# A third pair of row tiles on seven block products, and the loads of x, constants and splits moved to make room for it

## The chip, the cores and the metric

One core of one Trainium2 chip runs the whole kernel as one program on five engines: TensorE (PE), VectorE (DVE), ScalarE (ACT), GpSimd (POOL) and the DMA-issuing SyncE (SP). The metric is the device time of one execution in microseconds; lower is better. Before: 63.87 us, median of three runs (63.62 to 64.38).

## The reference

`x` is 8 tiles of 128 rows by 512 columns; each tile has its own low-rank adapter (rank 16), chosen by `itok`.

```python
c   = x @ W + (x @ A[itok]) @ Bm[itok]                     # a LoRA layer, rank 16 per tile
res = c @ W_base.T + b_base                                # the base of the second layer
prob = softmax(c @ W_gate.T)                               # 8 experts, top 2, renormalised
hw  = (c @ A_expert) * route_w                             # 8 experts x rank 16 = 128 columns
out = x + res + hw @ B_expert
```

## The kernel before, in words

The two weight matrices are first folded into one matrix C (512 by 648): 8 gate columns, 128 expert columns H, 512 output columns. Every fp32 matrix is split into a high and a low part (`hi` by a rounding copy on ACT, `lo = raw - hi` on DVE), and each product is three matmuls (`product`, lines 806 to 809). So a block costs PE three matmuls per 128 rows of contraction.

The fold runs until 18.6 us, then the product of the adapters' B part with the fold (`lb`, lines 1018 to 1024, needs the adapters' loads), then the row tiles in pairs q = 0 to 3 (tiles 2q and 2q + 1). PE follows an order written out by hand (lines 1026 to 1080). For a tile, `Left` is x times gate, H and half of the output columns plus the adapter's A columns (408 columns, four chunks of contraction), `Right` the other 256 output columns. `T1(q)` transposes the small `x @ A` rows, which DVE has split (`split_xa`); ACT copies them out (`copy_xa_t`); `Lora_left(q)` and `Lora_right(q)` add the adapter. DVE's `gate(t)` picks the top 2 and scales H, with two sigmoids on ACT (`prob_top`); `T2(t)` transposes the result `hw`, which ACT and DVE split (`split_hw`); `Delta(t)` multiplies it by the experts' B and closes the tile.

Pairs in `SEVEN`, (2, 3) before, use a scheme of seven block products, M1 to M7, instead of eight for a pair's 2 by 2 blocks. M5, M4, M3, M2 take the place of the two `Left` with as many matmuls; M1, M7, M6 (18 matmuls of 256 columns) take the place of the two `Right` (24). The scheme pays with sums on other engines: `sum_x` and `sum_x_inner` (sums of x blocks, POOL), `split_la_pair` (adapter columns, POOL), `split_xd` (split of the x sums, ACT and DVE), sums of C blocks (`x3`, `x4`, `cs`, DVE) with their splits, copies of M5, M4 and a right block out of PSUM on ACT (`copy_m5`, `copy_m4`, `copy_right_a`), and `sum_z`, `sum_e`, `seed_u` or `sum_u1`, which combine them.

Each engine runs its list in order and waits on semaphores. SP loads W, x of tiles 0 and 1, the experts' B and the bias, waits for all eight adapter loads (`lora_loaded`, line 280) and only then loads x of tiles 2 to 7. POOL reads the eight adapter numbers into registers (line 325), issues the adapter loads on its own DMA queue (line 328), and then makes the constants (lines 330 to 342).

Of the kernel before, what the change touches and what calls it, by code (L numbers as in the profile page):

```python
# [5 lines left out]
F32 = mybir.dt.float32  # L6
F32R = mybir.dt.float32r
# [19 lines left out]
SEVEN = (2, 3)  # L27
# [15 lines left out]
def adaln_ffn_kernel(nc, x_t, itok, fold_in, lora, ffn_b, bias, out):  # L43
    ctx = ExitStack()
    with ctx:
# [12 lines left out]
        bias_raw = sb("bias_raw", [1, D])  # L58
# [12 lines left out]
        bias_hi = sb("bias_hi", [1, D], F32R)  # L71
        bias_lo = sb("bias_lo", [1, D], F32R)
# [25 lines left out]
        hw_lo = sb("hw_lo", [P, 2, P], F32R)  # L98
        la_diff = sb("la_diff", [P, 2, 2, R])
# [25 lines left out]
        x_mix = [part(x_flat, 2 * k * D, 3, 2 * P) for k in range(2)]  # L125
# [87 lines left out]
        def xd(x, q):  # L213

            return quarters(x, SEVEN.index(q))[:, 0:3]

        def xd_chunk(x, q, which, c):
            return xd(x, q)[:, which, c * P:(c + 1) * P]

        def xd_free(q):  # L220
            return 2 * SEVEN.index(q) + 1

# [42 lines left out]
        def sync_program(sp):  # L265
# [58 lines left out]
        def gpsimd_program(pool):  # L324
            _, adapters = nc.values_load_multi_w_load_instructions(  # L325
                itok[0:1, :], engines=[mybir.EngineType.Pool], min_val=0, max_val=NA - 1)
            for b in range(NT):
                pool.dma_start(lora_raw[:, b, :], lora[bass.ds(adapters[b], 1), :, :].rearrange("a p c -> (a p) c")).then_inc(lora_loaded, DMA)  # L328

            nc.gpsimd.memset(ident[:], 0.0).then_inc(ident_zero, 1)  # L330
# [24 lines left out]
            def sum_x(q):  # L355
# [3 lines left out]
                pool.wait_ge(x_lo_done, 2 * k + 2)  # L359
# [9 lines left out]
            def split_la_pair(q):  # L369
# [7 lines left out]
                pool.wait_ge(left_done, 2 * SEVEN[0] - 1 + q % 2)  # L377
# [11 lines left out]

            def sum_u2(q):  # L390
# [8 lines left out]
            split_la(1)  # L399
            sum_x(2)  # L400
            sum_x_inner(2)
            split_la(2)
            sum_x(3)
            split_la(3)
            split_la_pair(2)
            sum_x_inner(3)
            split_la_pair(3)
            sum_u2(3)

        def scalar_program(act):  # L410
# [17 lines left out]

            split_x(0)
            split_x(1)  # L430
            act.wait_ge(bias_loaded, DMA)
            nc.scalar.copy(bias_hi[:], bias_raw[:]).then_inc(bias_hi_done, 1)
# [3 lines left out]
            act.wait_ge(ffn_b_loaded, DMA)  # L436
            nc.scalar.copy(ffn_b_hi[:], ffn_b_raw[:]).then_inc(ffn_b_hi_done, 1)
# [22 lines left out]
            split_x(2)  # L460
# [4 lines left out]
            split_x(3)  # L465

            def split_x_outer(q):
                nc.scalar.copy(quarters(x_hi, q)[:, 0:4:3], quarters(x_raw, q)[:, 0:4:3]).then_inc(x_hi_done, 1)

            def split_x_inner(q):  # L470
                act.wait_ge(x_summed[SEVEN.index(q)], 1)
                nc.scalar.copy(quarters(x_hi, q)[:, 1:3], quarters(x_raw, q)[:, 1:3]).then_inc(x_hi_done, 1)

            def split_xd(q):
                act.wait_ge(x_mixed[SEVEN.index(q)], 3)
                act.wait_ge(lg_done, xd_free(q))
                nc.scalar.copy(xd(x_hi, q), x_mix[SEVEN.index(q)]).then_inc(xd_hi_done, 1)

            def split_cs(which, n):
                act.wait_ge(cs_summed, n)  # L480
                nc.scalar.copy(cs_hi[:, which], cs_raw[which]).then_inc(cs_hi_done, 1)
# [3 lines left out]
            act.wait_ge(x_loaded[4], DMA)  # L485
            act.wait_ge(x_loaded[5], DMA)
# [4 lines left out]
            nc.scalar.mul(c_hi[:, X3, :, A_GH], c_hi[:, X4, :, GH_COLS].bitcast(F32), -1.0).then_inc(x3_gh_done, 1)  # L491

# [41 lines left out]
            split_x_inner(2)  # L534
            prob_top(0)
            prob_top(1)
            act.wait_ge(x4_lo_done, 1)
            nc.scalar.mul(c_lo[:, X3, :, A_GH], c_lo[:, X4, :, GH_COLS].bitcast(F32), -1.0).then_inc(x3_gh_done, 1)
            split_hw(0)
            split_cs(SUM1, 2)  # L540
            split_hw(1)
            split_xd(2)

            copy_xa_t(1)
            act.wait_ge(x3_lo_done, 1)
# [9 lines left out]
            split_cs(SUM7, 4)  # L555
            split_cs(SUM6, 1)
            copy_right_a(2)
            split_hw(3)
            act.wait_ge(x_loaded[6], DMA)
            act.wait_ge(x_loaded[7], DMA)  # L560
            split_x_outer(3)
            split_x_inner(3)

# [28 lines left out]
        def vector_program(dve):  # L592
# [27 lines left out]
            dve.wait_ge(ffn_b_hi_done, 1)  # L620
            lo(ffn_b_lo[:], ffn_b_raw[:], ffn_b_hi[:], ffn_b_lo_done)
# [21 lines left out]
            split_x(2)  # L643
# [11 lines left out]
            split_x(3)  # L655
# [24 lines left out]

            def sum_e(q):
                k = SEVEN.index(q)
                dve.wait_ge(m5_copied, k + 1)
                dve.wait_ge(m4_copied, k + 1)
                nc.vector.tensor_tensor(mix(q)[:, 0], mix(q)[:, 0], mix(q)[:, 1], ALU.subtract).then_inc(e_done, 1)
# [70 lines left out]
            split_x_outer(2)  # L756

            gate(0)
            gate(1)
            split_x_inner(2)  # L760
# [4 lines left out]
            split_cs(SUM1, 1)  # L765
# [3 lines left out]
            sum_e(2)  # L769
            split_cs(SUM7, 2)  # L770
# [11 lines left out]
            split_cs(SUM6, 3)  # L782
            split_hw(4)
            seed_u(2)
            sum_e(3)
# [19 lines left out]
        def tensor_program(pe):  # L805
# [54 lines left out]
            def M5(q):  # L860
                pe.wait_ge(x_lo_done, 2 * q + 2)
                pe.wait_ge(la_lo_done, 2 * q + 2)
                pe.wait_ge(yl_done, 2 * q - 3)
                if q == SEVEN[0]:
                    pe.wait_ge(cr_lo_done, 2)
                    pe.wait_ge(x5_hi_gh_moved, DMA)
                    pe.wait_ge(x5_lo_gh_moved, DMA)
                seven_left(2 * q, 2, X5, q, True).then_inc(m5_done, 1)

            def M4(q):  # L870
                pe.wait_ge(yl_done, 2 * q - 2)
                if q == SEVEN[0]:
                    pe.wait_ge(x4_lo_done, 1)
# [249 lines left out]
```

## Time and profile before

| what | value |
|---|---|
| runs | 64.38, 63.87, 63.62 us; median 63.87 |
| profiled execution | 64.03 us, span 62.8 us |
| busy: PE, DVE, ACT, POOL | 59.0, 47.6, 35.8, 23.6 us |
| TensorE clock granted | 1.0 of full speed |

The profiled execution is one run; its span is the time from the first to the last instruction, and the other 1.2 us lie around it. An engine's busy time counts its instructions alone, not its DMA issues. Start times below are microseconds from the start of the span. Successive matmuls overlap, so a matmul's cost to PE is the distance between two starts, not its length.

### The profile page before, as it was taken

How to read it: one execution, taken by the hardware profiler on the slowest of the kernel's cores; microseconds unless marked ns; L12 is line 12 of the kernel's file. 1: busy time of each engine (PE TensorE's matmuls, PEld its weight loads, DVE VectorE, ACT ScalarE, POOL GpSimd, SP SyncE). 2: the span in 40 equal slices, each digit the busy share in tenths (PEclk: the TensorE clock that was granted, in tenths of full speed). 3: DMA queues.
4: the chain of work that ended last, by engine and by line, in shares of the span. 5: the costliest groups of instructions: out<-in, count | busy, mean ns of one | idle time of the engine just before them, and what ended most of it. 6: DMA issues, size and time to landing. Idle time of an engine off the chain costs nothing.

```text
span 62.8 us, 1315 instructions
## 1 busy us (share of the span) xinstructions
PE 59.0 (94%) x406; PEld 57.6 (92%) x406; DVE 47.6 (76%) x138; ACT 35.8 (57%) x91; POOL 23.6 (38%) x46
## 2 busy tenths in 40 slices
PE   4989999999999999999999899999999999999950
PEld 4979999999999999999999699979999999999930
DVE  0958698974799999999868648797966595988530
ACT  1751879636399776075353369958167544177420
POOL 1000699899810399899119970000000000000400
DMA  0799999900999105333323241281003500004436
GB/s 0 231 307 332 343 385 411 333 18 16 306 261 381 57 7 158 77 71 61 71 58 78 58 83 35 56 286 74 0 0 149 185 10 0 0 0 167 167 129 205
DMA packets 5528, 8.74 MB, mean 139 GB/s; under 512 B 1009, under 2 KB 2065, under 8 KB 5522
## 3 DMA queue, kind: packets, MB, share of 16 engines
q1 hardware_dynamic: 4978, 7.88, 39.6%
q0 software_dynamic: 256, 0.52, 2.3%
q10 hardware_dynamic: 288, 0.27, 1.3%
q8 instruction: 3, 0.05, 0.4%
q14 instruction: 3, 0.02, 0.1%
HBM read 5.26 MB, written 2.10 MB: 117 GB/s over the span
## 4 chain that ended last, share of the span: by engine, by line
PE 36%; DVE 19%; issue 14%; ACT 11%; POOLq 8%; DMA 6%; POOL 1%; DVEq 0%; ACTq 0%
PE bank L807 11%; PE bank L809 10%; PE bank L808 10%; POOLq L325 8%; DMA lora_raw<-lora 6%; DVE c_lo L596 4%; DVE x_lo L596 2%; PE bank L933 2%; PE bank L950 2%; DVE w_raw L657 2%; ACT top_prob L503 2%; ACT c_hi L451 2%; POOL lora_raw L328 1%; DVE bw_lo L596 1%; ACT w_raw L441 1%
## 5 line engine op out<-in xcount | busy, mean ns | idle before, releaser
L807 PE MATMUL bank<-c_hi,x_hi 128*128 128x408 f32 (+1 forms) x40 | 13.6, 339 | 0.0
L808 PE MATMUL bank<-c_lo,x_hi 128*128 128x408 f32 (+1 forms) x40 | 13.4, 334 | 0.0
L809 PE MATMUL bank<-c_hi,x_lo 128*128 128x408 f32 (+1 forms) x40 | 13.4, 334 | 0.0
L395 POOL TENSOR_TENSOR x_raw<-x_raw 128x256 f32<-128x256 f32 x1 | 0.7, 737 | 21.2 <-DVE x_raw L702 21.2
L596 DVE TENSOR_TENSOR x_lo<-x_raw,x_hi 128x512 fp32r<-128x512 f32 (+1 forms) x10 | 8.0, 824 | 0.0
L807 PEld LDWEIGHTS bank<-c_hi,x_hi 128*128 128x128 f32 x40 | 7.5, 188 | 0.1
L808 PEld LDWEIGHTS bank<-c_lo,x_hi 128*128 128x128 f32 x40 | 7.5, 188 | 0.0
L809 PEld LDWEIGHTS bank<-c_hi,x_lo 128*128 128x128 f32 x40 | 7.5, 188 | 0.0
L503 ACT ACTIVATE top_prob<-top_val 128x1 f32<-128x1 f32 x16 | 3.8, 287 | 6.2 <-DVE top_val L735 6.0
L328 POOL DMA_DIRECT2D lora_raw<-lora x8 | 4.4, 554 | 6.5 <-issue 6.3
L807 PE MATMUL bank<-ffn_b_hi,hw_hi 128*128 128x256 f32 x16 | 4.8, 298 | 0.0
L809 PE MATMUL bank<-ffn_b_hi,hw_lo 128*128 128x256 f32 x16 | 4.5, 281 | 0.0
L808 PE MATMUL bank<-ffn_b_lo,hw_hi 128*128 128x256 f32 x16 | 4.5, 280 | 0.0
L416 ACT CAST wt_hi<-w_raw 128x512 fp32r<-128x512 f32 x4 | 2.5, 620 | 2.8 <-DMA w_raw<-fold_in 2.7
L510 ACT CAST hw_hi<-bank 128x128 fp32r<-128x128 f32 x8 | 2.1, 265 | 3.1 <-PE bank L950 3.1
L596 DVE TENSOR_TENSOR hw_lo<-bank,hw_hi 128x128 fp32r<-128x128 f32 x8 | 2.3, 289 | 2.0 <-ACT hw_hi L510 2.0
L807 PE MATMUL bank<-cs_hi,x_hi 128*128 128x256 f32 x12 | 3.7, 310 | 0.0
L514 ACT COPY w_raw<-bank 128x256 f32<-128x256 f32 x8 | 2.9, 379 | 1.3 <-PE bank L809 1.2
L975 PE MATMUL bank<-const-bfloat16-1.0 128*128 128x128 bf16 x24 | 2.7, 309 | 0.9 <-PEq L1116 0.9
L596 DVE TENSOR_TENSOR wg_lo<-w_raw,wg_hi 128x648 fp32r<-128x648 f32 (+2 forms) x5 | 3.4, 697 | 0.2
L596 DVE TENSOR_TENSOR wt_lo<-w_raw,wt_hi 128x512 fp32r<-128x512 f32 x4 | 2.8, 691 | 1.0 <-ACT wt_hi L416 0.8
L809 PE MATMUL bank<-cs_hi,x_lo 128*128 128x256 f32 x12 | 3.4, 282 | 0.0
(137 smaller groups left out, 185.0 us busy)
## 6 DMA issues: line engine op xcount, KB each, us to landing
x_raw<-x_t SPq DMA_DIRECT2D x8, 256.0 KB, 4.9
out<-w_raw SPq DMA_DIRECT2D x7, 256.0 KB, 2.0
w_raw<-fold_in SPq DMA_DIRECT2D x4, 256.0 KB, 4.8
w_raw<-fold_in SPq DMA_DIRECT2D x3, 324.0 KB, 4.9
bw_rows<-bw_hi SPq DMA_DIRECT2D x16, 40.5 KB, 2.1
lora_raw<-lora POOLq DMA_DIRECT2D x8, 64.0 KB, 3.7
bw_rows<-bw_lo SPq DMA_DIRECT2D x8, 40.5 KB, 2.0
ffn_b_raw<-ffn_b SPq DMA_DIRECT2D x1, 256.0 KB, 6.6
```

What stands on the lines that cost most here:

```text
L325: _, adapters = nc.values_load_multi_w_load_instructions(itok[0:1, :], engines=[mybir.EngineType.Pool], min_val=0, max_val=NA - 1)
L328: pool.dma_start(lora_raw[:, b, :], lora[bass.ds(adapters[b], 1), :, :].rearrange("a p c -> (a p) c")).then_inc(lora_loaded, DMA)
L416: nc.scalar.copy(wt_hi[:, m, :], raw_wt(m)).then_inc(w_hi_done, 1)
L451: nc.scalar.copy(cl_hi[:, i, LORA_LEFT], bank[i][:, 0:LEFT]).then_inc(cl_hi_done, 1)
L503: nc.scalar.activation(top_prob[:, t % 2, n:n + 1], top_val[:, t % 2, 1 - n:2 - n], ACT.Sigmoid, bias=top_val[:, t % 2, n:n + 1], scale=-1 ...
L510: nc.scalar.copy(hw_hi[:, t % 2, :], t2_bank[:, 0:P]).then_inc(hw_hi_done, 1)
L514: nc.scalar.copy(y_out[:, t, y_of_left_bank(t)], left(t)[:, in_left_bank(t)]).then_inc(yl_done, 1)
L596: nc.vector.tensor_tensor(out, raw, hi.bitcast(F32), ALU.subtract).then_inc(done, 1)
L807: nc.tensor.matmul(out, a_hi, b_hi, start=first, stop=False, skip_group_check=True)
L808: nc.tensor.matmul(out, a_hi, b_lo, start=False, stop=False, skip_group_check=True)
L809: return nc.tensor.matmul(out, a_lo, b_hi, start=False, stop=last, skip_group_check=True)
L975: nc.tensor.matmul(bwr_bank[:, 0:P], ones, ones, start=True, stop=True)
```

## The change

`SEVEN` becomes (1, 2, 3), so tiles 2 and 3 also go through the seven products. Around that:

- SP no longer waits for the adapters: it issues the bias, x of tiles 2 to 5, the experts' B and x of tiles 6 and 7 right behind x of tiles 0 and 1.
- POOL makes four of its constants ahead of the adapter numbers, takes over the split of the bias and all `sum_e`, and sums x for pairs 1, 2 and 3 in one row before `split_la_pair`.
- The outer blocks of x of pair 1 are split ahead of the adapters' split on ACT and DVE, in the place of the bias.
- The split of the experts' B moves from behind the adapters' split to after the x4 split on ACT and behind `gate(1)` on DVE.
- On DVE `split_x_inner(2)` and the split of the first C sum move ahead of `gate(0)`. On ACT `split_xd(2)` moves to directly ahead of `copy_xa_t(2)`.
- The x sums of pairs 2 and 3 get a buffer of their own, `x_mix_later`; the bias is loaded into a corner of it.

```diff
-SEVEN = (2, 3)
+SEVEN = (1, 2, 3)
...
             load_x(0)
             load_x(1)
+            sp.dma_start(bias_raw, bias.rearrange("o (h n) -> (o h) n", h=2)).then_inc(bias_loaded, DMA)
+            for t in range(2, 6):
+                load_x(t)
             sp.dma_start(ffn_b_raw[:], ffn_b).then_inc(ffn_b_loaded, DMA)
-            sp.dma_start(bias_raw[:], bias).then_inc(bias_loaded, DMA)
-
-            sp.wait_ge(lora_loaded, NT * DMA)
-            for t in range(2, NT):
+            for t in range(6, NT):
                 load_x(t)
...
+            nc.gpsimd.memset(ident[:], 0.0).then_inc(ident_zero, 1)
+            nc.gpsimd.iota(expert_id[:], pattern=[[1, E]], base=0, channel_multiplier=0,
+                           allow_small_or_imprecise_dtypes=True).then_inc(const_ready, 1)
+            nc.gpsimd.memset(xa_rows[:], 0.0).then_inc(const_ready, 1)
+            nc.gpsimd.memset(bw_rows[:, 1].bitcast(F32), 0.0).then_inc(odd_zeros, 1)
+
             _, adapters = nc.values_load_multi_w_load_instructions(
...
             split_la(1)
+            sum_x(1)
+            sum_x_inner(1)
             sum_x(2)
             sum_x_inner(2)
-            split_la(2)
             sum_x(3)
-            split_la(3)
+            sum_x_inner(3)
+            split_la_pair(1)
             split_la_pair(2)
-            sum_x_inner(3)
+            sum_e(1)
             split_la_pair(3)
+            sum_e(2)
+            sum_e(3)
             sum_u2(3)
...
             Lora_right(0, (0, 1))
-            Left(2, ALL)
+            M5(1)
+            M4(1)
             T2(0)
-            Left(3, ALL)
+            M3(1)
+            M2(1)
             T2(1)
...
             M4(2)
+            M1(1)
             T2(2)
             M3(2)
             M2(2)
             T2(3)
 
-            Right(2, ALL)
+            M7(1)
             T1(2)
-            Right(3, ALL)
+            M6(1, (0, 1))
             Lora_left(2)
```

SP's queue before, from the last of W to the first of the bias rows (L280, a wait, stands ahead of the six loads of x):

```order
L270 DMA w_raw<-fold_in 128x512
L273 DMA x_raw<-x_t 128x512 x2
L277 DMA ffn_b_raw<-ffn_b 128x512
L278 DMA bias_raw<-bias 1x512
L273 DMA x_raw<-x_t 128x512 x6
L296 DMA bw_rows<-bias_hi 1x4x256 x2
```

The same place in the changed kernel:

```order
L268 DMA w_raw<-fold_in 128x512
L271 DMA x_raw<-x_t 128x512 x2
L275 DMA x_mix_later<-bias 2x256
L271 DMA x_raw<-x_t 128x512 x4
L278 DMA ffn_b_raw<-ffn_b 128x512
L271 DMA x_raw<-x_t 128x512 x2
L294 DMA bw_rows<-bias_hi 1x4x256 x2
```

All eight loads of x now stand in a row with no wait between them, with the bias and the experts' B among them.

DVE before, from the split of tile 1's `x @ A` to the first instructions of `gate(0)` (L735 on; `x_lo` is the outer split of pair 2):

```order
L722 TENSOR_TENSOR xa_rows<-bank1,xa_rows 128x16
L596 TENSOR_TENSOR c_lo<-w_raw,c_hi 128x2x256
L596 TENSOR_TENSOR c_lo<-w_raw,c_hi 128x2x392
L596 TENSOR_TENSOR x_lo<-x_raw,x_hi 128x2x256
L735 MAX top_val<-bank0 128x8
L737 MAX_INDEX top_idx<-top_val,bank0 128x8
```

The same place in the changed kernel (`gate(0)` begins with L740):

```order
L727 TENSOR_TENSOR xa_rows<-bank1,xa_rows 128x16
L611 TENSOR_TENSOR c_lo<-w_raw,c_hi 128x2x256
L611 TENSOR_TENSOR c_lo<-w_raw,c_hi 128x2x392
L611 TENSOR_TENSOR x_lo<-x_raw,x_hi 128x2x256
L611 TENSOR_TENSOR x_lo<-x_raw,x_hi 128x512
L611 TENSOR_TENSOR cs_lo<-w_raw,cs_hi 128x512
L740 MAX top_val<-bank0 128x8
```

Two more splits, the inner half of pair 2 and the first C sum, stand ahead of `gate(0)`.

ACT before, from `copy_m4(2)` to `copy_xa_t(2)` (`bank6` holds T2, `bank3` T1; L510 is `split_hw`):

```order
L527 COPY x_raw<-bank1 128x256
L510 CAST hw_hi<-bank6 128x128
L481 CAST cs_hi<-w_raw 128x512 x2
L531 COPY x_raw<-bank0 128x256
L510 CAST hw_hi<-bank6 128x128
L468 CAST x_hi<-x_raw 128x2x256
L472 CAST x_hi<-x_raw 128x512
L497 CAST xa_t<-bank3 114x128
```

The same place in the changed kernel:

```order
L542 COPY x_raw<-bank1 128x256
L525 CAST hw_hi<-bank6 128x128
L546 COPY x_raw<-bank0 128x256
L525 CAST hw_hi<-bank6 128x128
L445 CAST x_hi<-x_raw 128x2x256
L456 CAST x_hi<-x_raw 128x512
L464 CAST x_hi<-x_mix_later 128x768
L512 CAST xa_t<-bank3 114x128
```

Two C-sum splits have left this place for an earlier one, and `split_xd(2)` (768 columns) now stands between the second `hw_hi` and `xa_t`.

## Rows read from the trace of the kernel before

**Rows 1.** Page, part 1: busy time, share of the span, instructions.
```profile
PE 59.0 (94%) x406; PEld 57.6 (92%) x406; DVE 47.6 (76%) x138; ACT 35.8 (57%) x91; POOL 23.6 (38%) x46
```

**Rows 2.** Chain that ended last, in order of time: start, us, what.
```profile
10.93 3.67 DMA lora_raw<-lora
14.62 0.72 ACT lb_hi L435 x2
...
16.50 0.30 DVE bank L631
```

**Rows 3.** Timeline of PE, 30 to 46 us: start, us, line, tiles [idle before].
```profile
30.18 0.35 PE L807 MATMUL bank<-c_hi,x_hi 128*128 128x408 f32 x1
...
32.41 0.27 PE L950 MATMUL bank<-ident,hw 128*128 128x128 f32 x1
...
35.17 0.30 PE L950 MATMUL bank<-ident,hw 128*128 128x128 f32 x1 [0.25 <-DVE hw_lo L596]
...
36.16 0.39 PE L807 MATMUL bank<-ffn_b_hi,hw_hi 128*128 128x256 f32 x1
...
36.97 0.52 PE L933 MATMUL bank<-bw_rows,xa_t 114*128 114x392 f32 x2
...
42.19 0.30 PE L950 MATMUL bank<-ident,hw 128*128 128x128 f32 x1
...
42.69 0.29 PE L807 MATMUL bank<-cr_hi,x_hi 128*128 128x256 f32 x1
42.81 0.28 PE L808 MATMUL bank<-cr_lo,x_hi 128*128 128x256 f32 x1
...
45.29 0.52 PE L933 MATMUL bank<-bw_rows,xa_t 114*128 114x392 f32 x2
```

**Rows 4.** Adapter loads on POOL, the window of the first of eight.
```profile
L328 POOL DMA_DIRECT2D lora_raw<-lora x1: 687/687/687, 6.8 to 6.8; - x1
...
DMA to landing us min/median/max: 4.7/4.7/4.7
```

**Rows 5.** DMA queues, 7.5 to 10.5 us: packets; then queue, packets, MB, share.
```profile
DMA packets 610, 1.17 MB, mean 389 GB/s; under 512 B 72, under 2 KB 72, under 8 KB 610
...
q1 hardware_dynamic: 610, 1.17, 103.7%
```

**Rows 6.** Timeline of SP's queue: start, us, DMA issues.
```profile
6.33 0.35 SPq L278 DMA_DIRECT2D bias_raw<-bias  x1
14.62 2.72 SPq L273 DMA_DIRECT2D x_raw<-x_t  x6
```

**Rows 7.** Timeline of POOL, 13 us: the largest constant.
```profile
13.19 2.26 POOL L342 MEMSET bw_rows<- 128x2592 f32 x1
```

**Rows 8.** Timeline of DVE, 15 to 37 us.
```profile
15.06 0.76 DVE L596 TENSOR_TENSOR lb_lo<-lora_raw,lb_hi 128x256 fp32r<-128x256 f32 x2 [0.89 <-ACT lb_hi L435]
...
24.45 1.24 DVE L596 TENSOR_TENSOR x_lo<-x_raw,x_hi 128x512 fp32r<-128x512 f32 x1
...
30.53 0.16 DVE L735 MAX8 top_val<-bank 128x8 f32<-128x8 f32 x1
...
33.74 0.78 DVE L596 TENSOR_TENSOR x_lo<-x_raw,x_hi 128x512 fp32r<-128x512 f32 x1
...
36.02 0.68 DVE L596 TENSOR_TENSOR cs_lo<-w_raw,cs_hi 128x512 fp32r<-128x512 f32 x1
```

**Rows 9.** Timeline of ACT, 35 to 45 us.
```profile
35.67 0.84 ACT L477 CAST x_hi<-x_raw 128x768 fp32r<-128x768 f32 x1
...
41.88 0.37 ACT L531 COPY x_raw<-bank 128x256 f32<-128x256 f32 x1 [0.55 <-DVE xa_rows L722]
42.53 0.27 ACT L510 CAST hw_hi<-bank 128x128 fp32r<-128x128 f32 x1 [0.27 <-PE bank L950]
42.69 0.62 ACT L468 CAST x_hi<-x_raw 128x512 fp32r<-128x512 f32 x1
...
44.08 0.27 ACT L497 CAST xa_t<-bank 114x128 fp32r<-114x128 f32 x1 [0.24 <-PE bank L919]
```

More of the change, by code:

```diff
@@ L124, in adaln_ffn_kernel @@
         cs_raw = [part(w_flat, at * D, 2, HALF) for at in (NT, 6, 7)]
-        x_mix = [part(x_flat, 2 * k * D, 3, 2 * P) for k in range(2)]
+        x_mix = [part(x_flat, 0, 3, 2 * P), x_mix_later[:, 0], x_mix_later[:, 1]]
         bank = [ctx.enter_context(nc.psum_tensor(f"bank{i}", [P, 512], F32)) for i in range(8)]
@@ L435, in scalar_program, with split_x_inner, split_xd, split_cs @@
                 nc.scalar.copy(lb(lb_hi, h), raw_lb(h)).then_inc(lb_hi_done, 1)
-            act.wait_ge(ffn_b_loaded, DMA)
-            nc.scalar.copy(ffn_b_hi[:], ffn_b_raw[:]).then_inc(ffn_b_hi_done, 1)
+            def split_x_inner(q):
+                act.wait_ge(x_summed[SEVEN.index(q)], 1)
+                nc.scalar.copy(quarters(x_hi, q)[:, 1:3], quarters(x_raw, q)[:, 1:3]).then_inc(x_hi_done, 1)
+            def split_xd(q):
+                act.wait_ge(x_mixed[SEVEN.index(q)], 3)
+                if q == 1:
+                    act.wait_ge(lg_done, 1)
+                else:
+                    act.wait_ge(left_done, 2 * q)
+                nc.scalar.copy(xd(x_hi, q), x_mix[SEVEN.index(q)]).then_inc(xd_hi_done, 1)
+            def split_cs(which, n):
+                act.wait_ge(cs_summed, n)
+                nc.scalar.copy(cs_hi[:, which], cs_raw[which]).then_inc(cs_hi_done, 1)
             def copy_c01_raw(i):
@@ L464, in scalar_program @@
             nc.scalar.copy(bw_hi[:, 0:HALF], bwr_bank[:, 0:HALF]).then_inc(bw_hi_done, 1)
[L465 to L481, printed above, removed]
+            split_x_inner(1)
             act.wait_ge(x3_summed, 1)
             nc.scalar.copy(c_hi[:, X3, :, A_RIGHT], x3_raw).then_inc(x3_hi_done, 1)
-            act.wait_ge(x_loaded[4], DMA)
-            act.wait_ge(x_loaded[5], DMA)
             split_x_outer(2)
@@ L491, in scalar_program @@
             nc.scalar.mul(c_hi[:, X3, :, A_GH], c_hi[:, X4, :, GH_COLS].bitcast(F32), -1.0).then_inc(x3_gh_done, 1)
+            act.wait_ge(ffn_b_loaded, DMA)
+            nc.scalar.copy(ffn_b_hi[:], ffn_b_raw[:]).then_inc(ffn_b_hi_done, 1)
+            split_x_inner(2)
             def copy_xa_t(q):
@@ L533, in scalar_program @@
             copy_xa_t(0)
-            split_x_inner(2)
-            prob_top(0)
-            prob_top(1)
+            split_cs(SUM1, 2)
             act.wait_ge(x4_lo_done, 1)
             nc.scalar.mul(c_lo[:, X3, :, A_GH], c_lo[:, X4, :, GH_COLS].bitcast(F32), -1.0).then_inc(x3_gh_done, 1)
+            prob_top(0)
+            copy_m5(1)
+            prob_top(1)
+            copy_m4(1)
             split_hw(0)
-            split_cs(SUM1, 2)
+            split_cs(SUM7, 4)
+            copy_right_a(1)
+            split_xd(1)
             split_hw(1)
-            split_xd(2)
+            split_cs(SUM6, 1)
             copy_xa_t(1)
-            act.wait_ge(x3_lo_done, 1)
             copy_left(0)
@@ L764, in vector_program @@
             split_hw(1)
-            split_cs(SUM1, 1)
+            sum_z(1)
+            split_xd(1)
+            split_cs(SUM7, 2)
             gate(2)
             gate(3)
-            sum_e(2)
-            split_cs(SUM7, 2)
+            split_cs(SUM6, 3)
+            seed_u(1)
             split_xa(4)
```

101 lines of the change are left out of this document (50 added, 51 removed).

## The prediction

> **What bounds the kernel now.** I read the page's shares first, then the chain that ended last in order of time, then the timelines of PE, DVE and ACT beside each other, and last the DMA queues of the first 15 us. PE is busy for 94% of the span [rows 1], and from about 4 us its matmuls follow one another with hardly a gap, so time goes only when PE has fewer matmuls, or comes when PE has to wait. In the timeline its waits in the middle are small. Twelve matmuls of 408 columns take 32.41 - 30.18 = 2.23 us, 0.186 each. From 30.18 to `T2(1)` at 35.17 there are 24 of them and one transpose (0.1): 0.4 us of the 4.99 are wait. From `Lora_left(1)` at 36.97 to `T2(3)` at 42.19 there are 24, a transpose and the adapter's two: about 0.3 us of the 5.22 are wait [rows 3]. After `Lora_left(2)` at 45.29 PE waits for nothing any more.
>
> The chain shows the second half of the matter: it does not run through PE before 35 us. It comes from the last adapter load (issued at 10.93, landed at 14.62), through ACT's split of the adapters, to DVE's diagonal sum at 16.50 [rows 2], and from there through the splits on ACT and DVE without rest to `gate(0)` at 30.53 [rows 8] and to `T2(1)`. So up to `T2(1)` PE runs only just ahead of a chain that starts with the adapters' landing and has no slack.
>
> **The change part by part.** *PE.* The two `Left` of pair 1 go and M5, M4, M3, M2 come: 24 matmuls of 408 columns for 24. The two `Right` are 24 matmuls of 256 columns, M1, M7, M6 are 18. A start of the 256-column kind follows the last by 42.81 - 42.69 = 0.12 us [rows 3], so PE saves 6 x 0.12 = 0.72 us. That is the whole direct gain. M1 (0.72) moves ahead of `T2(3)`, so between `T2(3)` and `Lora_left(2)` only 12 matmuls stay of 24.
>
> *DVE up to `gate(0)`.* The experts' B split leaves the place ahead of the diagonal sum: the adapters' low part ends at 15.06 + 0.76 = 15.82, the sum starts at 16.50 [rows 2, 8], so the chain gains 0.68 us there. The split of tile 2 that also leaves sat in the shadow of an ACT copy: nothing. Two splits are put directly ahead of `gate(0)`: one like the x split of 0.78, one like the `cs` split of 0.68 [rows 8], together about 1.4 us with the overlap of neighbours. `gate(0)` then starts at 30.53 - 0.68 + 1.4 = 31.25, 0.7 us later, if the adapters land when they did.
>
> *`T2(1)`.* Before, it comes 4.64 us after `gate(0)` starts, with both gates, one x split, the `xa` split and `hw_lo` of tile 0 between [rows 3, 8]. Now the experts' B split (0.1 us shorter) stands for the x split: 31.25 + 4.55 = 35.8. PE itself would be there at 30.18 + 24 x 0.186 + 0.1 = 34.7, so it waits about a microsecond.
>
> *`Delta(1)` and `Lora_left(1)`.* ACT now does `copy_right_a(1)` and `split_xd(1)` ahead of the second `hw_hi`. The copy can start when the `xa` rows of tile 2 are done, about 0.5 us ahead of `T2(1)`, and takes 0.37, the split 0.84 [rows 9]: `hw_hi` starts 0.7 us after `T2(1)` instead of 0.35. `Lora_left(1)` was 1.80 us after `T2(1)` [rows 3]; now 1.80 + 0.35, so 35.8 + 2.15 = 37.95 against 36.97.
>
> *`T2(3)`.* It was 5.22 us after `Lora_left(1)`, 0.3 of them wait. M1 adds 0.72; DVE also gets `seed_u(1)` and the third `cs` split there and loses `sum_e(2)` and the second one. Between +0.42 (the wait goes) and +0.72 (it stays) I take +0.55: 37.95 + 5.77 = 43.7.
>
> *`Lora_left(2)`.* It needs `copy_xa_t(2)`. After `T2(3)` ACT has `hw_hi`, which began 0.34 us after it (42.53), 0.27 long, two x splits of 0.62, the new `split_xd(2)` of 0.84 and `xa_t` of 0.27 [rows 3, 9]: 2.96 us end to end, 2.5 with the overlap of neighbours; with the hand-over to PE I take 2.6. PE alone would need 12 x 0.12 + 0.2 = 1.6. Before, 3.1 us of matmuls lay there and covered all of it; that cover is what the saving removes. So 43.7 + 2.6 = 46.3 against 45.29: one microsecond late, and from here the program is the old one, with nothing that PE waits for. The sums taken from DVE after this point gain nothing.
>
> *Loads.* This is the part that the trace of before does not show directly. SP's seven issues between the bias and the bias rows now follow at 6.33 [rows 6] instead of six of them waiting for the adapters. From 7.5 to 10.5 us queue q1 (SP's) moved 1.17 MB and the adapters' queue not one packet, though the first adapter load was issued at 6.8; it landed 4.7 us after its issue, the last one 3.67 [rows 2, 4, 5]. So the adapters got their turn only when SP's queue ran dry. Six loads of x of 256 KB are 1.57 MB more, at 389 GB/s [rows 5] 4.0 us. The bounds for the last adapter's landing: 14.6 if nothing of that delays it (earlier is excluded, it isn't issued earlier), 14.6 + 4.0 = 18.6 if it waits for all. At its issue SP's queue will hold about what it held when the first load was issued, so 10.93 + 4.7 = 15.6; with the seven loads of 64 KB ahead of it, 0.46 MB or 1.2 us more, 16.8. I take 16.3, near the row of the first load. That is 1.7 us later, and as the chain from the landing has no slack, `gate(0)` and all behind it move by 1.7.
>
> A rule of the Trainium skill speaks against this delay. DMA: Bandwidth & Descriptors, Queues, rings and completion order, has each DMA engine take turns between the queues that it has work for. By that the adapters would get their turns among SP's packets and land at 14.6, and the time would be that of rival 1. This trace does not agree: no adapter packet in 3 us while SP's queue was full.
>
> *POOL's constants.* The largest takes 2.26 us [rows 7], all four under 3. They lie beside the reading of the adapter numbers, in which POOL computed nothing until 6.8: I cost them at nothing. If the reading queued behind them, the loads would be issued up to 2.6 us later and land at about 17.2, inside the same bounds. POOL's sums of x start behind the adapters' split, so their end moves with the landing, as M5(1) does; what margin is left between the two no row here gives, and I cost it at nothing.
>
> *Sum.* Against the profiled execution: 1.0 for the chain behind `gate(0)` and its like, 1.7 for the adapters: 64.03 + 2.7 = 66.73. That execution lies 0.16 above the median of the runs shown, so 66.6 us.
>
> **The rivals.**
> 1. *The adapters land on time, the longer lists alone count.* For it: 1.57 MB may yet be interleaved, as the queues weren't both filled anew in the trace. Against it: rows 5. Time: 63.87 + 1.0 = 64.9, and 64.4 to 65.5 with the bounds of the steps.
> 2. *Not slower: the adapters on time, and DVE runs free of POOL.* DVE's split at 24.45 took 1.24 us beside a POOL sum, the like one at 33.74 took 0.78 [rows 8]. POOL starts its sums some 0.9 us earlier, as its constants are out of the way, so they fall beside DVE's reads of PSUM. Price: 0.5 us there, and up to 0.5 us for a wait of `gate(1)`; then `T2(1)` comes at 34.8, `Lora_left(2)` at 45.3, and the time is 63.9. It decides from the point where the landing stays at 14.7 or earlier and that split takes no more than 0.8. Against it: POOL has three more microseconds of sums in the same stretch.
> 3. *Every new step is covered and PE's count decides.* The waits of 0.7 us ahead of `T2(1)` and `T2(3)` go as well as the 0.72, and the ACT list ahead of `Lora_left(2)` gives one microsecond back: 63.87 - 0.5 = 63.4. For it to be more, that list too must be covered, which its order forbids.
>
> **How the numbers follow.** The late adapters get 0.58, rival 1 gets 0.22, rival 2 0.14, rival 3 0.06. The likeliest gives 66.6; its own range, from a landing at 15.6 to 18.6, is 65.9 to 68.9. The range for 8 in 10 reaches from rival 2 with a little of its spread, 63.7, to 68.6. A measurement of this kernel tells about 1%, 0.64 us. Slower by more: the forecast and 0.15 of rival 1, 0.73. Faster by more: most of rival 3 if its bound is too tight, 0.05. The rest, 0.22, within 1%.
>
> **What would show it.** Right: the last adapter lands after 15.6, ACT sits idle ahead of its split, `gate(0)` starts after 32, and PE has a gap of about a microsecond ahead of `T2(1)` and again ahead of `Lora_left(2)`. The delay is wrong if adapter packets move between 8 and 10 us beside SP's, with a landing by 15. The chain is wrong if PE passes `Lora_left(2)` before 45.3 with the adapters on time; then the forecast of slower is wrong altogether.

## The result, and the profile after

The changed kernel takes 67.24 us (median of 10 runs, 65.80 to 69.65) against 64.29 (10 runs, 63.62 to 64.77). The ratio is 1.032, 95% interval 1.024 to 1.040; in a second set of runs it is 1.048 (1.041 to 1.055). Ratios leave disturbed runs out, so they need not be the quotient of two medians. The change makes the kernel 3 to 5% slower. The profiled execution took 68.9 us (span 67.7), which is 1.7 above its own median; why, the rows show.

The loads first. ACT's split of the adapters in the changed kernel (start, us, what, idle before):

```profile
17.09 0.71 ACT L452 CAST lb_hi<-lora_raw 128x256 fp32r<-128x256 f32 x2 [3.81 <-DMA lora_raw<-lora]
```

Its DMA queues, 7.5 to 10.5 us and then 10.5 to 13 us (packets, MB, share of 16 engines):

```profile
q1 hardware_dynamic: 624, 1.18, 103.9%
...
q1 hardware_dynamic: 408, 0.74, 77.0%
q0 software_dynamic: 120, 0.26, 27.9%
```

The split began at 14.62 before [rows 2]; now ACT stands idle for 3.81 us ahead of it and the last adapter lands at 17.09. Up to 10.5 us the picture is that of [rows 5]: SP's queue alone. From 10.5 us on both queues move side by side, about 3 to 1. In the trace of before both move in that stretch too, but the other way round, as SP's queue had little left (10.5 to 13 us):

```profile
q0 software_dynamic: 250, 0.52, 56.4%
q1 hardware_dynamic: 133, 0.23, 23.8%
```

So the adapters' packets begin to move at nearly the same time in both kernels, between 10.5 and 11.5 us. What the change takes from them is their share from then on.

PE of the same execution (start, us, line, tiles, idle before), from `Lora_left(0)` to `Lora_left(2)`:

```profile
30.86 0.60 PE L945 MATMUL bank<-bw_rows,xa_t 114*128 114x392 f32 x2
...
33.49 0.60 PE L815 MATMUL bank<-c_hi,x_hi 128*128 128x408 f32 x1 [1.79 <-DVE x_lo L611]
...
37.34 0.27 PE L962 MATMUL bank<-ident,hw 128*128 128x128 f32 x1
...
39.67 0.27 PE L962 MATMUL bank<-ident,hw 128*128 128x128 f32 x1
...
41.67 0.53 PE L945 MATMUL bank<-bw_rows,xa_t 114*128 114x392 f32 x2
...
47.45 0.30 PE L962 MATMUL bank<-ident,hw 128*128 128x128 f32 x1
...
50.05 0.63 PE L945 MATMUL bank<-bw_rows,xa_t 114*128 114x392 f32 x2 [0.60 <-ACT xa_t L512]
```

The largest gap of PE, 1.79 us, lies ahead of `M5(1)` at 33.49, where the forecast had none. The row names DVE's `x_lo` as releaser, but `M5` waits for several semaphores, and the split named had long been done. The other one is POOL's `split_la_pair(1)`. POOL, 28 to 34 us (the five instructions of that function, and the first of the next one, for pair 2):

```profile
29.60 0.77 POOL L380 TENSOR_TENSOR la_diff<-lora_raw 128x64 f32<-128x64 f32 x1
30.32 0.98 POOL L381 CAST c_hi<-lora_raw 128x64 fp32r<-128x64 f32 x1
31.24 0.70 POOL L383 CAST c_hi<-la_diff 128x64 fp32r<-128x64 f32 x1
31.91 0.76 POOL L385 TENSOR_TENSOR c_lo<-lora_raw,c_hi 128x64 fp32r<-128x64 f32 x1
32.63 0.76 POOL L388 TENSOR_TENSOR c_lo<-la_diff,c_hi 128x64 fp32r<-128x64 f32 x1
33.47 0.32 POOL L380 TENSOR_TENSOR la_diff<-lora_raw 128x64 f32<-128x64 f32 x1
33.73 0.24 POOL L381 CAST c_hi<-lora_raw 128x64 fp32r<-128x64 f32 x1
```

It ends at 32.63 + 0.76 = 33.39, and `M5(1)` starts 0.1 later. The same two instructions that take 0.32 and 0.24 us for pair 2 take 0.77 and 0.98 here, where DVE splits without rest.

The Trainium skill (SBUF — State Buffer, Who interferes with whom) says that a DVE instruction with both inputs in SBUF and a GpSimd instruction that reads SBUF cannot read together: one waits until the other is through. The rows agree: 0.24 plus one split of 0.68 is 0.92, and the cast took 0.98.

What follows the gap belongs to this execution and some others, not to all. TensorE's clock in tenths of full speed, from the page, and the windows of 4 us (length, busy PE, PEld, DVE, ACT, POOL, granted clock, DMA share, GB/s):

```profile
PEclk9999999999999999999955999999999999999999
...
32.00:36.00 4.00, 2.51 (x8) 2.47 (x9) 3.04 (x13) 0.66 (x3) 2.62 (x7) 0.70 0.33 66
36.00:40.00 4.00, 4.00 (x22) 3.87 (x21) 1.92 (x8) 2.44 (x8) 0.93 (x2) 0.88 0.32 66
```

After the gap the clock falls to the lower of its two levels, 1.2 GHz, for about 3.4 us: matmuls of 408 columns start 0.34 us apart instead of 0.186. So `M5` and `M4` end late, the copy of `M5` on ACT, which stands ahead of the sigmoids of `gate(1)`, does too, and DVE waits 1.75 us for these:

```profile
37.09 0.17 DVE L746 TENSOR_TENSOR weighted<-onehot,top_prob 128x16 f32<-128x16 f32 x1 [1.75 <-ACT top_prob L518]
```

### The profile page after: what moved, and what is told of

It reads as the page before. It is cut to its first block, busy times and chain, and to the rows that moved or that the text cites. A ratio compares the mean times of both kernels' runs of the same rounds, so it can differ in the third digit from the quotient of the medians.

```text
span 67.7 us, 1323 instructions
## 1 busy us (share of the span) xinstructions
PE 61.8 (91%) x400; PEld 59.7 (88%) x400; DVE 48.1 (71%) x139; ACT 36.8 (54%) x94; POOL 30.8 (46%) x56
## 4 chain that ended last, share of the span: by engine, by line
PE 61%; DVE 15%; ACT 10%; issue 5%; DMA 4%; ACTq 0%
PE bank L815 13%; PE bank L817 12%; PE bank L816 12%; PE bank L823 7%; PE bank L825 5%; DMA w_raw<-fold_in 4%; DVE c_lo L611 4%; PE bank L993 3%; DVE x_lo L611 3%; ACT x_hi L464 2%; ACT c_hi L482 2%; PE bank L945 2%; PE bank L997 2%; DVE w_raw L676 1%; PE bank L962 1%
## 5 line engine op out<-in xcount | busy, mean ns | idle before, releaser
L816 PE MATMUL bank<-c_lo,x_hi 128*128 128x408 f32 (+1 forms) x36 | 12.9, 358 | 0.0
L817 PE MATMUL bank<-c_hi,x_lo 128*128 128x408 f32 (+1 forms) x36 | 12.8, 356 | 0.0
L397 POOL TENSOR_TENSOR x_raw<-x_raw 128x256 f32<-128x256 f32 x3 | 2.6, 868 | 16.4 <-ACT x_raw L542 12.0
L611 DVE TENSOR_TENSOR x_lo<-x_raw,x_hi 128x512 fp32r<-128x512 f32 (+1 forms) x9 | 6.5, 751 | 0.8 <-ACT x_hi L445 0.8
L815 PE MATMUL bank<-cs_hi,x_hi 128*128 128x256 f32 x18 | 5.6, 310 | 0.0
L816 PE MATMUL bank<-cs_lo,x_hi 128*128 128x256 f32 x18 | 5.1, 281 | 0.0
L817 PE MATMUL bank<-cs_hi,x_lo 128*128 128x256 f32 x18 | 5.1, 281 | 0.0
L404 POOL TENSOR_TENSOR x_raw<-x_raw 128x256 f32<-128x256 f32 x1 | 0.7, 737 | 7.6 <-DVE x_raw L707 7.6
L369 POOL TENSOR_TENSOR x_raw<-x_raw 128x512 f32<-128x512 f32 x3 | 3.9, 1295 | 0.2
L746 DVE TENSOR_TENSOR weighted<-onehot,top_prob 128x16 f32<-128x16 f32 x8 | 1.5, 186 | 3.0 <-ACT top_prob L518 2.2
```

Source lines behind the costliest of these rows:

```text
L369: nc.gpsimd.tensor_tensor(x[:, 1:3], x[:, 1:3], x[:, 0:4:3], ALU.add).then_inc(x_summed[k], 1)
L397: nc.gpsimd.tensor_tensor(mix(q)[:, 0], mix(q)[:, 0], mix(q)[:, 1], ALU.subtract).then_inc(e_done, 1)
L611: nc.vector.tensor_tensor(out, raw, hi.bitcast(F32), ALU.subtract).then_inc(done, 1)
L815: nc.tensor.matmul(out, a_hi, b_hi, start=first, stop=False, skip_group_check=True)
L816: nc.tensor.matmul(out, a_hi, b_lo, start=False, stop=False, skip_group_check=True)
L817: return nc.tensor.matmul(out, a_lo, b_hi, start=False, stop=last, skip_group_check=True)
```

## The experiments

Two theories stood against each other after the result: that the late adapters cost most of the loss, as forecast, and that POOL's longer list, with POOL and DVE slowing each other, costs it wherever the loads stand.

**The changed kernel again** (`after_again`, no edit).

> The changed kernel once more, for a second profile and more times. In the first profile TensorE waited 1.8 us ahead of M5(1) at 33.49 and then had half its clock for 3.4 us. Late-adapters theory: last adapter lands at about 17, gate(0) at about 33, the time 66 to 67.5. If the clock fall is a part of every execution, the granted clock is again under 1.0 behind M5(1); if only of some, this profile may show the wait of about 1.8 us with the full clock and a time near 66.

67.24 us (67.11 to 67.39), ratio 1.048. The profile (67.39 us, clock 1.0 throughout) has the landing at 16.32, `gate(0)` at 33.48, `T2(1)` at 38.07 and `Lora_left(2)` at 48.58. The clock's fall is no necessary part of the loss.

**Before, with only SP's loads in the new order** (`b_x_ahead`).

```diff
             load_x(0)
             load_x(1)
+            sp.dma_start(bias_raw[:], bias).then_inc(bias_loaded, DMA)
+            for t in range(2, 6):
+                load_x(t)
             sp.dma_start(ffn_b_raw[:], ffn_b).then_inc(ffn_b_loaded, DMA)
-            sp.dma_start(bias_raw[:], bias).then_inc(bias_loaded, DMA)
-            sp.wait_ge(lora_loaded, NT * DMA)
-            for t in range(2, NT):
+            for t in range(6, NT):
                 load_x(t)
```

> The kernel before, with SP's loads alone in the order of the change (no wait for the adapters; bias, x of 2 to 5, the experts' B, x of 6 and 7). Late-adapters theory: the last adapter lands near 17 instead of 14.6, the chain behind it has no slack, so 66 to 66.5, ratio 1.03 to 1.04. Rival, that the cost is GpSimd's split_la_pair(1) ahead of M5(1), which this kernel lacks: 64 to 64.5, ratio 1.00 to 1.01.

65.63 us, ratio 1.025 (1.015 to 1.035). The time lies between what the two theories expected. The last adapter lands at 17.01, 2.4 us later than in [rows 2], but `T2(1)` comes only 1.5 later, at 36.69. Of the 0.9 us between, DVE shows 0.56: the split of tile 3 that took 1.24 us beside a POOL sum [rows 8] takes 0.68, since with x early POOL's sums fall elsewhere.

```profile
26.84 0.68 DVE L596 TENSOR_TENSOR x_lo<-x_raw,x_hi 128x512 fp32r<-128x512 f32 x1
```

So the early loads alone cost 1.2 to 1.6 us, and they give a little back on DVE.

**The changed kernel, but SP waits for the adapters after x of tiles 2 and 3** (`a_adapters_first`).

```diff
-            for t in range(2, 6):
-                load_x(t)
+            load_x(2)
+            load_x(3)
+            sp.wait_ge(lora_loaded, NT * DMA)
+            load_x(4)
+            load_x(5)
```

> The changed kernel with one wait more on SP: only x of tiles 2 and 3 are ahead of the adapters, the rest of x and the experts' B behind their landing. Late-adapters theory: 0.52 MB instead of 1.57 MB ahead, the last adapter lands 1.0 to 1.7 us earlier, about 15.6 to 16, and the time falls by as much, to 64.7 to 65.3. Rival, fair turns between the queues: landing and time as in the changed kernel, 66 to 67.

65.90 us (65.19 to 66.50), ratio 1.031 (1.019 to 1.042), 1.3 us under the changed kernel on the same chip. The last adapter lands at 14.91. PE of the profile (65.19 us):

```profile
30.80 0.42 PE L818 MATMUL bank<-c_hi,x_hi 128*128 128x408 f32 x1 [0.22 <-DVE x_lo L614]
...
35.75 0.30 PE L965 MATMUL bank<-ident,hw 128*128 128x128 f32 x1 [0.16 <-DVE hw_lo L614]
...
37.91 0.53 PE L948 MATMUL bank<-bw_rows,xa_t 114*128 114x392 f32 x2
...
43.69 0.30 PE L965 MATMUL bank<-ident,hw 128*128 128x128 f32 x1
...
46.28 0.62 PE L948 MATMUL bank<-bw_rows,xa_t 114*128 114x392 f32 x2 [0.58 <-ACT xa_t L515]
```

`M5(1)` waits 0.22 us only, and `T2(1)`, `Lora_left(1)`, `T2(3)`, `Lora_left(2)` stand at 35.75, 37.91, 43.69, 46.28. The prediction's chain for adapters on time was 35.8, 37.95, 43.7, 46.3. But the time is above the 64.7 to 65.3 that was expected. By the medians (before is 64.42 beside these runs) 1.3 us of the loss of 2.8 come back and 1.5 stay; by the ratios (1.048 and 1.031) 1.1 come back and 2.0 stay. This profile is the fastest of the four runs. So the late adapters are shown as a large part of the loss, about half of it or less, and not as most of it.

**POOL's `split_la_pair(1)` ahead of its sums for pair 3** (`a_pair_early`).

```diff
+            split_la_pair(1)
             sum_x(3)
             sum_x_inner(3)
-            split_la_pair(1)
             split_la_pair(2)
```

> The changed kernel with GpSimd's split_la_pair(1) ahead of sum_x(3) and sum_x_inner(3), so that it runs at about 28 to 30 instead of 29.6 to 33.4. Theory that this split holds up M5(1): M5(1) starts near 31.5, right behind Lora_right(0), the 1.8 us wait goes, and the time falls to 65 to 65.7; no clock fall. Rival, that VectorE's chain to T2(1) sets the time anyway: TensorE then waits at T2(0) and T2(1) instead, 66 to 67, no change beyond the spread.

69.16 us, ratio 1.071 (1.057 to 1.084): a miss. The five instructions took 0.24 to 0.33 us each and ended at 28.93, but the sums for pair 3 moved in front of `gate(0)`. DVE, 28 to 35 us:

```profile
28.86 2.11 DVE L611 TENSOR_TENSOR c_lo<-w_raw,c_hi 128x512 fp32r<-128x512 f32 x2
30.90 2.37 DVE L611 TENSOR_TENSOR x_lo<-x_raw,x_hi 128x512 fp32r<-128x512 f32 x2
33.19 1.76 DVE L611 TENSOR_TENSOR cs_lo<-w_raw,cs_hi 128x512 fp32r<-128x512 f32 x1
34.87 0.16 DVE L740 MAX8 top_val<-bank 128x8 f32<-128x8 f32 x1
```

The `cs` split of 0.68 us [rows 8] took 1.76 beside POOL's long sums (1.15 to 1.60 us each), and `gate(0)` came at 34.87. The sums themselves took 0.73 to 1.30 us earlier in the same run, so where the two engines meet both lose time.

**The kernel before again** (`before_again`, no edit).

> The kernel before, unchanged: a second profile of it, to see how much the start of a profiled execution varies by itself. In the five profiles of changed kernels so far the fold's first matmul started between 5.88 and 7.49 us, in the one of before at 5.55. Theory (the start varies by chance from one execution to the next): the time is 64 to 65 us, the first matmul of the fold may lie anywhere from 5.5 to 7.5, and the last adapter lands at 14.6 within 0.5 us whatever it is. Rival (the change delays the start, by its loads or constants): the first matmul is again at 5.5 to 5.7.

64.56 us. The fold's first matmul starts at 6.47 us, against 5.55 in the profile of before; the landing is 15.01, `T2(1)` 35.72. So the start varies by itself, by up to a microsecond here, and with a landing 0.4 later the time is 0.5 longer.

**Adapter columns ahead of the x-sum split on ACT** (`a_xa_first`).

```diff
-            split_xd(2)

             copy_xa_t(2)
+            split_xd(2)
```

> The changed kernel, but ACT copies the adapter columns of pair 2 ahead of its split of the pair's x sums, so that 768 columns no longer stand ahead of Lora_left(2). Theory (the list on ACT sets Lora_left(2), 2.6 us after T2(3)): Lora_left(2) comes 1.8 to 2.0 us after T2(3), where PE's own matmuls end, and the time falls by 0.7 us, from 67.2 to about 66.5. Rival (what is put behind is needed soon after, by M7(2) or Right of the next pair, so the wait only moves): Lora_left(2) comes earlier, but PE waits again before 54 us and the time stays within 0.3 us of 67.2.

67.24 us, ratio 1.049 (1.041 to 1.056): no gain. The rival was right. `Lora_left(2)` did come 1.86 us after `T2(3)` (47.57 after 45.71), but PE then waits at `M5(3)`:

```profile
50.24 0.42 PE L814 MATMUL bank<-c_hi,x_hi 128*128 128x408 f32 x1 [0.38 <-ACT w_raw L529]
```

ACT's `copy_left(2)` frees that bank, stands behind the sigmoids of `gate(4)`, and these wait for DVE, which has three x splits ahead of `gate(4)`. The last matmul came 15.65 us after `Lora_left(2)` instead of 15.0.

**The two splits behind `gate(0)` instead of ahead of it** (`a_gates_early`).

```diff
-            split_x_inner(2)
-            split_cs(SUM1, 1)
             gate(0)
...
             split_hw(1)
+            split_x_inner(2)
             sum_z(1)
+            split_cs(SUM1, 1)
             split_xd(1)
```

> The changed kernel, but the two splits that the change put directly ahead of gate(0) on DVE (the inner half of pair 2 and the first C sum, 1.4 us) stand behind the second hw_lo again. Theory (DVE's list ahead of gate(0) sets T2(1), as the prediction's steps b and c have it): gate(0) starts 1.3 to 1.5 us earlier against the landing of the adapters (landing plus 15.8 instead of 17.2 us), but T2(1) comes only 0.4 to 0.6 us earlier, as M5(1), which waits for POOL, is then what it follows (24 matmuls of 0.186 and a transpose after M5(1)); the time falls by about 0.5 us, to 66.7. Rival (gate(0) doesn't set T2(1)): T2(1) stays, and the time stays at 67.2 or rises by up to 0.8, as gate(2) starts 1.4 us later after T2(1) and T2(3) waits for it.

67.84 us, ratio 1.064 (1.056 to 1.072). `gate(0)` starts 14.68 us after the landing (31.77 after 17.09) instead of 16.03, so the splits cost 1.35 there. `T2(1)` (37.23) then follows `M5(1)` (32.60) and gains 0.84 against the landing (20.14 us after it instead of 20.98). But 1.0 us is lost again ahead of `gate(2)`: `T2(3)` is 6.79 us after `Lora_left(1)` instead of 5.77. Nothing is gained, as the rival had it.

```profile
46.24 0.30 PE L962 MATMUL bank<-ident,hw 128*128 128x128 f32 x1 [0.83 <-DVE hw_lo L611]
```

**The sigmoids of `gate(1)` ahead of the copy of `M5(1)`** (`a_prob_first`).

```diff
-            copy_m5(1)
             prob_top(1)
+            copy_m5(1)
```

> The changed kernel, but on ACT the two sigmoids of gate(1) stand ahead of the copy of M5(1). Theory (the copy ties gate(1) to M5(1), and so to POOL's adapter split: DVE waited 1.75 us for these sigmoids in the first profile of the changed kernel and about 0.5 us in the other profiles): DVE's wait inside gate(1) goes to under 0.2 us, T2(1) comes 0.4 us earlier after T1(0) (7.33 to about 6.95), and the time falls by 0.4 us, to 66.8; no profile shows the clock's fall behind a late M5(1). Rival (T2(1) follows PE's matmuls from M5(1) on): the wait goes, but T2(1) and the time stay within 0.2 us of 67.2.

66.97 us, ratio 1.041 (1.034 to 1.047). DVE's wait inside `gate(1)` stayed, against both expectations: it is 0.54 us, as in the profile of before, which has no copy of `M5(1)` there. `T2(1)` came 4.64 us after `M5(1)`, PE's own pace. In that the rival was right; a gain of 0.3 us is not resolved.

**POOL's constants behind the adapter loads again** (`a_const_late`: the four instructions moved back).

> The changed kernel, but POOL makes its four first constants behind the issue of the adapter loads again, as before. Theory (the constants lie beside the reading of the adapter numbers and cost nothing, the landing is late because of the loads of x alone): the first adapter load is issued at 6.8 instead of 7.0 us, the last one lands at 16.2 to 17.1 as in the changed kernel, and the time stays within 0.4 us of 67.2. Rival (the constants delay the adapter loads or slow POOL): the last adapter lands by 15.5 and the time falls by 0.8 us or more.

67.30 us, ratio 1.047 (1.038 to 1.055), landing at 16.50: the constants cost nothing. This profile (66.84 us, clock 0.999) has no fall of the clock and serves below as the undisturbed picture of the changed kernel:

```profile
32.87 0.42 PE L815 MATMUL bank<-c_hi,x_hi 128*128 128x408 f32 x1 [1.77 <-DVE x_lo L611]
...
37.48 0.28 PE L962 MATMUL bank<-ident,hw 128*128 128x128 f32 x1
...
39.62 0.52 PE L945 MATMUL bank<-bw_rows,xa_t 114*128 114x392 f32 x2
...
45.40 0.30 PE L962 MATMUL bank<-ident,hw 128*128 128x128 f32 x1
...
47.99 0.63 PE L945 MATMUL bank<-bw_rows,xa_t 114*128 114x392 f32 x2 [0.58 <-ACT xa_t L512]
```

**Mended versions.** `a_v1` joins `a_adapters_first`, `a_gates_early` and `a_xa_first` and sums x of pair 1 on POOL ahead of its wait for the adapters:

```diff
+            sum_x(1)
+            sum_x_inner(1)
             pool.wait_ge(lora_loaded, NT * DMA)
             split_la(0)
             split_la(1)
-            sum_x(1)
-            sum_x_inner(1)
```

> The changed kernel with four edits together: SP waits for the adapters after x of tiles 2 and 3, the gates stand ahead of the two splits, the adapter columns of pair 2 are copied ahead of the split of its x sums, and POOL sums x of pair 1 while it would wait for the adapters. Theory (late adapters, the lists ahead of gate(0) and of Lora_left(2), and POOL's place ahead of M5(1) are all that the change costs): the last adapter lands at 14.9, M5(1) starts at 30.6 without a wait, T2(1) at 35.2, Lora_left(2) at 44.8, and the time is 64.2 to 64.6, that of the kernel before or a little under. Rival (the three more microseconds of POOL's and ACT's sums slow DVE wherever they stand, so the seventh of the products' matmuls is not to be had): 65 us or more, with DVE's splits of 512 columns at 1.0 us or over beside POOL.

65.64 us, ratio 1.027 (1.020 to 1.034): a miss, a microsecond above what was expected. `T2(1)` at 35.29 is as expected, with no wait at `M5(1)`; but `T2(3)` comes 6.78 us after `Lora_left(1)` and the end 15.64 after `Lora_left(2)`, the two paybacks just seen.

`a_v3` keeps the gates in place and also has `a_prob_first` and, on ACT, `copy_left(2)` ahead of `prob_top(4)`; `a_v4` is `a_v3` with the first C-sum split alone behind `gate(1)`'s `hw_lo`.

> The changed kernel with SP waiting for the adapters after x of tiles 2 and 3, POOL summing x of pair 1 while it would wait for the adapters, and three swaps on ACT: the sigmoids of gate(1) ahead of the copy of M5(1), the adapter columns of pair 2 ahead of the split of its x sums, and the copy of tile 2's left part ahead of the sigmoids of gate(4). Theory (every microsecond of the loss is a step of a list in front of a wait of PE): T2(1) comes 6.9 us after T1(0) instead of 7.46, T2(3) 5.8 after Lora_left(1) as before, Lora_left(2) 1.9 after T2(3) instead of 2.6, the last matmul 15.0 after that; the time is 65.9 minus 1.5 to 1.9, that is 64.0 to 64.4, equal to the kernel before. Rival (DVE, with its three splits ahead of gate(4), takes back what ACT gives): Lora_left(2) is early, but M5(3) waits as it did without the swap of the copy, and the time is 64.8 or more.

> The same, and on DVE the split of the first C sum (0.68 us) moved from ahead of gate(0) to behind hw_lo of tile 1. Theory (half of the 1.4 us fits on either side): T2(1) at PE's own pace, 6.7 us after T1(0), T2(3) 5.8 to 6.1 after Lora_left(1), time 63.7 to 64.2. Rival (any time taken from ahead of gate(0) comes back ahead of gate(2), as it did with both splits, when T2(3) came 6.8 us after Lora_left(1)): T2(3) comes 6.4 or more after Lora_left(1) and the time is that of the run without this move or more.

`a_v3`: 65.32 us (64.22 to 66.55, 12 runs), ratio 1.008 (1.002 to 1.013); `a_v4`: 65.75 us, ratio 1.012 (1.008 to 1.016). The medians lie 1.1 and 1.6 us above the 64.19 of before. Both miss what was expected of them. In `a_v3` the swap of `copy_left(2)` took the payback away: `Lora_left(2)` is 1.86 us after `T2(3)`, and the end 15.02 after it. What missed is the first half. Its profiled execution started late (first matmul of the fold at 6.84), and `gate(0)` came at 33.04 although the adapters had landed at 14.36. Part of that is a price of the mending itself: the sums that POOL now makes ahead of its wait lie beside DVE's split of the adapters, the first step of the chain from the landing. It took 1.83 to 1.88 us in the three mended versions, against 0.76 to 0.89 before and in the changed kernel:

```profile
15.38 1.84 DVE L614 TENSOR_TENSOR lb_lo<-lora_raw,lb_hi 128x256 fp32r<-128x256 f32 x2
```

Then `M3(1)` waited for the copy of `M5(1)`, which now stands behind the sigmoids, so that swap does harm here:

```profile
35.51 0.43 PE L818 MATMUL bank<-c_hi,x_hi 128*128 128x408 f32 x1 [0.61 <-ACT x_raw L541]
```

In `a_v4` 0.6 of the 0.68 us came back, as the rival said: `T2(3)` 6.38 us after `Lora_left(1)`. No version beats the kernel before.

## Why the prediction was right, and where it was not

The sign and most of the size were right: 66.6 forecast, 67.2 measured. How the loss is made up was not: 1.7 us were forecast for the late adapters and 1.0 for the longer lists, and with the adapters nearly on time (14.91 against 14.62) 1.1 to 1.3 came back and 1.5 to 2.0 stayed. That the sum came out near is in part luck. In the undisturbed profile, `a_const_late`, `Lora_left(2)` stands at 47.99, the 2.70 after 45.29 that the sum has, and the execution took 66.84 against 66.73. Why the medians lie 0.4 higher no profile shows. Step by step, against that profile:

- *The landing*: forecast 16.3, with 15.6 and 16.8 as its inner bounds. Measured 16.3 to 17.1, 16.75 in the mean, in seven profiles of kernels with the changed loads and 17.0 in `b_x_ahead`. That SP's loads of x delay the adapters and cost time is shown from both sides: moved alone they slow the kernel before by 1.2 to 1.6 us, and with most of them held back the changed one gains 1.1 to 1.3. How they delay was misread. The prediction had the adapters get their turn "only when SP's queue ran dry"; in the changed kernel they got it between 10.5 and 11.5 us, about as before, with SP's queue busy until past 15 us (75% of the engines from 15 to 16). They land late because they get a smaller share from then on, 0.26 of 1.00 MB up to 13 us instead of 0.52 of 0.75. So the size, taken from the landing of the first load, is partly luck. What holds the first packet back for more than 3 us after its issue, in both kernels, no run shows. And "no slack" was nearly so: in `b_x_ahead` a landing 2.4 later moved `T2(1)` by 1.5.
- *The Trainium skill's rule of turns* (DMA: Bandwidth & Descriptors, Queues, rings and completion order), which the prediction set aside: the trace agrees from 10.5 us on, when both queues move packets in the same stretch, and not from 7.5 to 10.5, when the adapters' queue moves none in the changed kernel and 8 packets in `b_x_ahead`. Whether it had packets ready by then no run shows. The landing at 14.6 that the prediction drew from taking turns does not follow: here turns are taken and the landing is 16.3 to 17.1.
- *`gate(0)`* was forecast 16.6 us after the landing and comes 16.02 after it (15.91 and 15.96 in the two profiles of before). The experts' B is worth 0.63 (costed 0.68): from the landing to the diagonal sum it is 1.25 us (16.50 to 17.75) instead of 1.88 (14.62 to 16.50). The two splits cost 1.31: from the first `xa` rows to `gate(0)` DVE needs 4.62 us (27.90 to 32.52) instead of 3.31 (27.22 to 30.53). The sum missed 0.56, which rival 2 had priced at 0.5: it argued that an x split is stretched by a POOL sum before [rows 8] and would not be any more: from the last split of C to the first `xa` rows DVE needs 6.17 us (21.73 to 27.90) instead of 6.73 (20.49 to 27.22). So 0.1 is left of the 0.7.
- *POOL's adapter split ahead of `M5(1)`* is the step that failed: "I cost it at nothing". POOL works from the landing without rest, 10.9 us of sums among it, and ends `split_la_pair(1)` 16.3 us after the landing; `M5(1)` waits 1.77 us. It is the collision with DVE more than the length of the list. The five instructions of that split took 3.8 us, and 1.24 for pair 2. With 1.24 the list would have ended 13.7 us after the landing, and PE was there at 14.6 (an estimate from these rows). The trace of before had the price, in the same cast without and beside DVE's splits:

```profile
16.83 0.24 POOL L349 CAST c_hi<-lora_raw 128x64 fp32r<-128x64 f32 x1
28.34 0.70 POOL L349 CAST c_hi<-lora_raw 128x64 fp32r<-128x64 f32 x1
```

  Of the signs named in advance, the late landing, ACT's idle time and a `gate(0)` after 32 were seen. The gap of PE ahead of `T2(1)` was not: it stood at `M5(1)`; the one ahead of `Lora_left(2)` was 0.58 us. `T2(1)` is the later of two chains, `gate(0)` + 4.58 through DVE (the distance in `a_adapters_first`) and `M5(1)` + 4.61 through PE's 24 matmuls (that in `a_const_late`):

```
kernel             landing  gate(0)  M5(1)   by DVE   by PE   T2(1) seen
a_const_late        16.50    32.52   32.87    37.10   37.48     37.48
a_xa_first          16.79    32.81   33.16    37.39   37.77     37.81
a_prob_first        16.58    32.61   32.97    37.19   37.58     37.61
a_gates_early       17.09    31.77   32.60    36.35   37.21     37.23
after_again         16.32    33.48   33.11    38.06   37.72     38.07
a_adapters_first    14.91    31.17   30.80    35.75   35.41     35.75
```

  In four of the six POOL sets the end. The forecast `T2(1)` with late adapters, 35.8 + 1.7 = 37.5, came true only because `gate(0)` was 0.4 us earlier than forecast and POOL 0.4 later than DVE: two errors that cancel.
- *From `T2(1)` to `Lora_left(2)`*: forecast 2.15 + 5.77 + 2.6; measured 2.14, 5.78 and 2.59. The stretch takes 10.51 us against 10.12 before, though PE has 0.72 us less to do in it: more than the saving went into waits, as argued. What the text did not see is that DVE's three splits ahead of `gate(4)` and `copy_left(2)` lie right behind: taking ACT's list away gained nothing.
- *POOL's constants*: at nothing, as measured.
- *The clock* was in no step. In the profile on record it adds about 1.6 us between `M5(1)` and `T2(1)` (6.18 instead of 4.61).

Rival 1's time, 64.9, was too low for what it described: with the adapters on time the profile that follows the chain to 0.1 us took 65.2, the median 65.9. That 0.7 above the profile is not explained by one profile; the varying start may be part of it.

## What to carry to other kernels

Work for a loaded engine that replaces work on the busy one must be followed to the wait that it feeds: here POOL's chain from the landing was unbroken, and "no row gives the margin" should have been a bound, found by adding up POOL's list. The bound must use the lengths that instructions have beside the other engine's work: at their lengths alone the list seemed to fit by 0.9 us, at those beside DVE it was 1.8 us late. When a list is relieved in front of one wait, look at the next wait of the same engine before counting the gain: the gains of `a_pair_early`, `a_xa_first` and `a_gates_early` were all given back a few microseconds later. A load that feeds a chain without slack belongs ahead of loads that don't, and moving those is a change of its own, to be timed alone.

## What the runs showed of the hardware

- A wait of PE of the same length, 1.77 to 1.79 us at `M5(1)`, was followed by the lower clock level in one profile and not in three others (`a_xa_first`, `a_prob_first`, `a_const_late`); in `a_pair_early` it followed a wait of 2.77 us at `T2(0)`. Of the first twelve executions of the changed kernel three have a mean granted clock of 0.975, and they are the three slowest (68.90, 69.01 and 69.65 us). What decides it is open.
- POOL and DVE slow each other: POOL's 0.24 us cast took 0.98 beside DVE's splits of 0.68, and DVE's 0.68 us split took 1.76 beside POOL's sums, which alone take 0.73 to 1.30.
- The start of the same program varies: the fold's first matmul came at 5.55 and 6.47 us in two profiles of before, and at 5.4 to 7.5 in those of changed kernels. In `after_again`, the latest start, it hid POOL's lateness, since PE arrived at `M5(1)` later by itself; `gate(0)` came 17.16 us after the landing there instead of 16.0, so the landing alone did not set it.
